# One subtraction instead of two for the low halves of a recurrent state, and one semaphore for them

**Profile.** How to read it: one execution, slowest core, us unless ns; L and a number is a source line. 1 busy time by engine, 2 the same in 40 slices (tenths; PEclk the granted TensorE clock), 3 DMA queues, 4 the chain that set the end, 5 groups by cost and what they waited for, 6 DMA issues and landing times.

```text
span 3181.4 us, 197028 instructions
## 1 busy us (share of the span) xinstructions
PE 2975.2 (94%) x81456; PEld 2806.0 (88%) x81456; DVE 2002.6 (63%) x11277; ACT 1547.6 (49%) x11117; POOL 438.9 (14%) x443
## 2 busy tenths in 40 slices
PE   7788999999999999999999999999999999999876
PEld 6787889999999999999999999999999999999754
DVE  6666676666666666666666666666666666666442
ACT  5555555455554554555555545555544444544211
POOL 0000001011111111111111110111111111111332
PEclk6688999999999999999999999999999999999988
DMA  3566533333333333333333323333333333332400
GB/s 113 198 195 185 174 117 106 97 100 100 97 102 102 99 104 96 97 107 103 97 97 102 105 89 104 101 104 97 103 103 101 96 103 102 104 99 86 123 18 1
DMA packets 138580, 336.11 MB, mean 106 GB/s; under 512 B 25949, under 2 KB 25949, under 8 KB 137696
## 3 DMA queue, kind: packets, MB, share of 16 engines
q1 hardware_dynamic: 114432, 272.99, 28.4%
q0 software_dynamic: 23264, 50.52, 5.2%
HBM read 275.90 MB, written 58.53 MB: 105 GB/s over the span
## 4 chain that ended last, share of the span: by engine, by line
PE 85%; DVE 6%; issue 4%; ACT 3%; DMA 1%; POOL 0%; DVEq 0%; SPq 0%; POOLq 0%; ACTq 0%
PE zb L850 25%; PE zb L858 24%; PE shared_up L956 11%; PE tile_up_and_down L1005 7%; PE tile_up_and_down L1019 5%; PE shared_down L969 5%; PE inputs_and_routes L914 3%; ACT hp L1120 2%; DVE pre L1286 2%; DVE hp L1293 1%; PE inputs_and_routes L992 1%; PE inputs_and_routes L1005 1%; DVE tile_room L1432 1%; DVE acc L1415 1%; PE shared_up L1019 1%
## 5 line engine op out<-in xcount | busy, mean ns | idle before, releaser
L1120 ACT ACTIVATE hp<-pre 128x4 f16<-128x4 f32 x4096 | 825.4, 202 | 1433.5 <-DVE pre L1286 1431.4
L850 PE MATMUL zb<-hp,wh 128*128 128x32 f16 x32768 | 1154.4, 177 | 96.7 <-ACT hp L1120 70.8
L850 PEld LDWEIGHTS zb<-hp,wh 128*128 128x128 f16 x32768 | 1040.7, 96 | 185.2 <-ACT hp L1120 129.4
L858 PE MATMUL zb<-hp,wh 128*128 128x32 f16 x32768 | 1182.0, 177 | 20.9 <-issue 14.2
L858 PEld LDWEIGHTS zb<-hp,wh 128*128 128x128 f16 x32768 | 1010.3, 96 | 28.1 <-issue 17.0
L1293 DVE TENSOR_TENSOR hp<-hist,hp 128x4 f16<-128x4 f32 x4096 | 666.5, 163 | 534.1 <-ACT hist L1122 456.0
L1286 DVE TENSOR_REDUCE pre<-zb 128x4 f32<-128x12 f32 x4096 | 682.0, 170 | 480.2 <-PE zb L858 378.8
L1122 ACT ACTIVATE hist<-pre 128x4 f32<-128x4 f32 x4096 | 788.3, 193 | 0.0
L956 PE MATMUL shared_up<-x1p,stream 128*128 128x128 f16 x6144 | 478.2, 221 | 10.0 <-issue 9.2
L956 PEld LDWEIGHTS shared_up<-x1p,stream 128*128 128x128 f16 x6144 | 366.5, 98 | 11.7 <-issue 8.7
L1132 ACT ACTIVATE zb<-xw 128x8 f32<-128x8 f32 x2048 | 342.1, 167 | 0.0
(11 more groups left out here) (132 smaller groups left out, 1902.9 us busy)
## 6 DMA issues: line engine op xcount, KB each, us to landing
stream<-shared_up_parts SPq DMA_DIRECT2D x256, 512.0 KB
stream<-shared_down_parts SPq DMA_DIRECT2D x256, 256.0 KB, 2.8
xn<-in_x SPq DMA_DIRECT2D x64, 128.0 KB
tile_room<-in_L_cond_W1e SPq DMA_DIRECT2D x16, 512.0 KB, 4.0
tile_room<-in_L_cond_W2e SPq DMA_DIRECT2D x16, 512.0 KB, 4.0
x_rows_all<-acc SPq DMA_DIRECT2D x64, 128.0 KB, 2.8
out<-acc SPq DMA_DIRECT2D x64, 128.0 KB
x_rows_all<-tile_room SPq DMA_DIRECT2D x4, 1792.0 KB, 9.2
```

What stands on the lines that cost most here:

```text
L850: nc.tensor.matmul(zs[:, to, j, 0:REP * B], wpart(wh, 1, k, (H * to + j) * P, P), h[:, k:k + 1, 0, :, 0].to_broadcast([P, REP, B]), start= ...
L858: mm = nc.tensor.matmul(zs[:, to, j, B:B + REP * B], wpart(wh, 0, k, (H * to + j) * P, P), h[:, k:k + 1, :, :, 0].to_broadcast([P, REP // ...
L1120: nc.scalar.activation(hp[:, s % 2, k, 0, :, :], pre[:, k, :, :], ACT.Tanh, scale=1.0 / WS)\
```

**Old kernel.**

- measured, median of 3: 3202.02 us (3194.79 to 3205.5)
- the profiled execution: its time, its span: 3183.12 us, 3181.4 us
- TensorE matmul busy: 2975.2 us, 94%
- TensorE weight load busy: 2806.0 us, 88%
- VectorE busy: 2002.6 us, 63%
- ScalarE busy: 1547.6 us, 49%
- first and last start of a step's matmul: 19.6 and 2965.6 us
- chain that ended last, by engine: PE 85%, DVE 6%, issue 4%, ACT 3%
- idle before line 1293, of it until line 1122 had ended: 534.1 us, 456.0 us (1899 times)
- idle before line 1286, of it until line 858 had ended: 480.2 us, 378.8 us (949 times)

**Computes.**

```python
# x: (2, 2048, 512) float32, cond_1024: (2, 512)
xw = einsum('ntd,dh->nth', x, Wx) + b
def step(prev_h, xw_t):
    next_h = tanh(xw_t + prev_h @ Wh)        # 2048 steps, one after the other
    return next_h, next_h
_, hs = scan(step, cond_1024, swapaxes(xw, 0, 1))
x = x + swapaxes(hs, 0, 1)
shared = silu(x @ w1) * (x @ w3) @ w2         # shared expert
# router: sigmoid, best 2 of 8 experts, gates
routed = sum over the 2 chosen experts of gate * gelu(x @ W1e) @ W2e
x = x + (shared + routed) / 3
```

**Modification.** The two subtractions of a step, each over 128 partitions x 4 elements, become one over 128 x 8. It waits for the semaphores of half b. One semaphore, h_ready, takes the place of one for each half, and TensorE waits for it once, ahead of all 16 matmuls of line 858; before, four of these ran between the two waits. The same is done for the starting state, once.

```diff
-        h_ready = [sem("h_ready_a"), sem("h_ready_b")]
+        h_ready = sem("h_ready")
...
             low(0, 1)
             low(1, 1)
-            pe.wait_ge(h_ready[0], (no + 1).v())
+            pe.wait_ge(h_ready, (no + 1).v())
             high(0, 0)
-            pe.wait_ge(h_ready[1], (no + 1).v())
             high(0, 1).then_inc(z_ready[0], 1)
             high(1, 0)
             high(1, 1).then_inc(z_ready[1], 1)
...
-        def dve_lo(dve, n, s, half):
-            no, k = step_no(n, s), slice(H * half, H * half + H)
-            dve.wait_ge(h_hi[half], (no + 2).v())
-            dve.wait_ge(h_kept[half], (no + 1).v())
-            nc.vector.tensor_tensor(hp[:, s % 2, k, 1, :, :], hist[:, n.mod(2), k, :, s:s + 1], hp[:, s % 2, k, 0, :, :],
-                                    ALU.subtract).then_inc(h_ready[half], 1)
+        def dve_lo(dve, n, s):
+            no = step_no(n, s)
+            dve.wait_ge(h_hi[1], (no + 2).v())
+            dve.wait_ge(h_kept[1], (no + 1).v())
+            nc.vector.tensor_tensor(hp[:, s % 2, :, 1, :, :], hist[:, n.mod(2), :, :, s:s + 1], hp[:, s % 2, :, 0, :, :],
+                                    ALU.subtract).then_inc(h_ready, 1)
...
                     if rnn and place == 1:
-                        dve_lo(dve, n, s, 0)
-                        dve_lo(dve, n, s, 1)
+                        dve_lo(dve, n, s)
```

More of the change, by code:

```diff
@@ L1506, in _ @@
             dve.wait_ge(dve_consts, 7)
[L1507 to L1511, removed]
+            dve.wait_ge(h_hi[0], 1)
+            dve.wait_ge(h_hi[1], 1)
+            nc.vector.tensor_tensor(hp[:, 1, :, 1, :, :], ct[:, :, :, :], hp[:, 1, :, 0, :, :], ALU.subtract).then_inc(h_ready, 1)
             dve.wait_ge(rw_hi, 1)
```

**Forecast.** It took each step as bound by TensorE's work or the loop through sums, tanh, subtraction and matmuls. 3202 + 86 for lengthened steps - 10 for VectorE's queue gave about 3278 us, between 3225 and 3325 us.

**Outcome.** Run time went up by 3.4%.

The kernel after takes 3312.34 us (3311.31 to 3315.55) against 3202.85 us, a ratio of 1.0342 with an interval of 1.0324 to 1.0359.

What follows compares the result with a forecast made beforehand.

Steps and rivals of the forecast that it cites:

- the loop from sum to sum sets the short steps: A step takes the longer of TensorE's own work or the loop sums, tanh, subtraction, matmuls, sums; 1.35 us where it binds.
- nothing is gained at the subtraction: On VectorE, the merged subtraction starts 0.10 us after half b's tanh, takes about 0.17 us, ends when the second did before.
- the forecast had 0.19: VectorE's work falls by about 0.19 us a step, mostly time in which it would wait for the tanh.
- four matmuls cost 0.10 us, and the loop goes to 1.45 us: Line 858's four matmuls needing only half a now follow half b, costing roughly 0.10 us; loop 1.35 to about 1.45 us.
- 60% of the steps grow by 0.07 us, 86 us in all: Of all 2048 steps, 60% lengthen by 0.07 us on average under the longer loop: about 86 us.
- 1.39 us, the mean of eight steps in one stretch: Step length where TensorE binds: eight steps took 11.12 us, 1.39 us each, used to judge how many are under 1.45 us.
- VectorE's freed queue gives back some 10 us: The hundred or so steps in which VectorE's own queue binds give back some 10 us.
- The way to a faster kernel: Rival: VectorE's queue binds often, 0.15 us saved in some 300 steps, about 3160 us; faster by over 0.3%, chance 0.07.

**Why the forecast of a slowdown was right, and what it mis-sized.**

The main cause is the joint wait, not the merged subtraction. With both subtractions kept and on time, and only TensorE waiting once for both, the kernel took 3309.04 us, 3.4% above the 3200.26 us of the kernel before on the same chip; the whole change took 3312.07 us there. Before, four of the 16 matmuls that read the low halves need half a alone. In the shortest steps (1.30 to 1.35 us from one first sum to the next) the first weight load of the 16 starts 0.88 us after the sum, and the last subtraction ends at 0.97. One joint wait moves that load to 1.03 us: from the end of the last subtraction to the next step's sum it is 0.46 us, where it was 0.36 in those steps before.

**That the loop from sum to sum sets the short steps.** The forecast said that a step takes the longer of two things, TensorE's own work or the loop through sum, tanh, subtraction and matmuls. Right: of 2047 steps 1200 were shorter than 1.38 us before, and none is after. They grew by 140 us together, the other 847 shrank by 7 in sum, by the two traces.

**That nothing is gained at the subtraction.** Right, but a little is lost there, which the forecast put at nothing. It had the merged subtraction start 0.10 us after the last float32 tanh, like the second of two. That tanh ends 0.71 us after the first sum in both kernels, but the merged subtraction starts 0.13 us after it in 795 of 2048 steps. On one chip, of the steps that were under 1.50 us before, the 589 with that late start were 20.4 us longer in sum with the whole change than with the joint wait and two subtractions; the 1057 others were 0.9 us shorter. The merged subtraction takes 168 ns and ends 0.98 us after the sum at the median, the second of two at 0.97. VectorE's busy time fell by 315 us, while its idle time ahead of the subtraction rose from 534 to 875 us. That is 0.15 us of work a step, where the forecast had 0.19.

**That four matmuls cost 0.10 us, and the loop goes to 1.45 us.** Right: 0.36 became 0.46, and the steps that were under 1.38 us have a mean of 1.45 us with the joint wait alone and 1.46 with the whole change.

**That 60% of the steps grow by 0.07 us, 86 us in all.** This is the step that was off. The share was right, 59% under 1.38 us, but the growth of those steps was 0.117 us on average. Up to some 0.01 us of it is no effect of the change, as the traced execution of the kernel before was 20 us faster than its median. The forecast leaned on 1.39 us, the mean of eight steps in one stretch, longer ones among them; the mean of the 1200 short steps is 1.34. To subtract the mean of a mixed stretch from the new bound understates the loss, because a step that is already long doesn't offset one that is short. Lifting each step of the trace before to the forecast's own 1.45 us gives 136 us. The sum came to 3278 us, a loss of 76, and 3312 was measured, a loss of 109; the error would have been larger if the long steps hadn't also shrunk by more than forecast, 35 us against 10.

**That VectorE's freed queue gives back some 10 us.** Not seen in the time, though the long steps did give back more. Two kernels on one chip, each held against the trace of the kernel before, show it: the 401 steps of 1.50 us and more shrank by 36.0 us with the change, and by 15.8 us with one joint wait and two subtractions. The difference of 20 us is offset by the other steps, which grew by 165.3 us with the change and by 145.8 without the merged subtraction; the late start told above accounts for that. With the first subtraction done as well, into a spare tile, the kernel was 0.25% slower than with the merged one alone, by ratios whose intervals overlap. The way to a faster kernel, that VectorE has no idle time before the sums in half of the steps and its queue binds in some 300, had a wrong premise: the 949 waits listed before line 1286 are only those longer than 0.15 us, and in the trace only 164 steps have no idle time at all before the next step's first sum. Those 164 took 1.38 us on average before and 1.48 after.

**TensorE's clock,** which the forecast left out, has a small part. The mean granted clock of the profiled executions was 0.957 before and 0.948 after, so time at 1.2 GHz rose from about 274 us (2 x 0.043 x 3181) to about 345 us, and it may be that the longer pauses of TensorE in each step bring this about; that is not shown. 44 steps ran at 2.4 GHz before and at 1.2 after, all or nearly all of their length; they grew by 12.4 us together. The 1776 steps that ran at 2.4 GHz in both traces grew by 111 of the 134 us, so most of the loss is there without any change of clock.

**What to carry to other kernels.**

In a loop that every step goes through, count what the consumer can start with the first half of its input before you merge two producers or two semaphores: the producer's end may not move at all, while the consumer's work that hid behind it comes after it. To size such a change, take the lengths of the single steps and lift each to the new bound, rather than a mean over a stretch. And keep the wait that matters on the instruction that does the work: a second wait beside it, even one already met, can turn it into an instruction of its own.

**What the runs showed of the hardware that was not expected.**

- A wait on TensorE that stands as its own instruction: from the end of the subtraction to the first weight load it was 0.12 us at the median, against 0.05 us where the weight load carries the wait; from there to the next sum it was 0.42 against 0.41. An added wait that was already met took the kernel from 3312.07 to 3467.57 us.
- Two subtractions of 128 x 4 elements that find their inputs ready take 0.27 us together, though each takes 0.16: the second starts 0.11 us after the first.
- A subtraction of twice the elements took 168 ns in place of 163.
- A subtraction that VectorE reaches after a wait started 0.10 us after the tanh that released it where VectorE had done only the sums before it (1188 steps of the kernel after), and 0.13 us after it in 795 steps, all with another piece of work in between; in 58 steps it had such a piece and started after 0.10 all the same. Why is not shown.
